# A graph-attention edge pass: one batch's work spread over three gathered batches, and the messages made ahead of the next batch's maxima

## The edit

`each_batch` hands a step six batches in place of four and takes seven instead of three of them out of the loop. In one step TensorE sums batch b, looks up b+1, folds and brings b+2 and spreads b+3. ScalarE in one step keeps the sums of b, weighs b+1, copies the maxima's source of b+3, and makes the one-hot rows of b+3 after that copy (before: those of b+3 in part ahead of the copy for b+2). VectorE merges b, makes arguments and messages of b+2, then the maxima of b+3, then the cells of b+4. `src_hot` and `cell_hot` get a second buffer. GpSimd waits for `looked` instead of `brought`. Masks are set at other places (`mask_chunks` becomes `mark_own` and `mark_others`, `mask_batch` is split), ScalarE's `fade` waits on a semaphore of its own, and SyncE's order follows the others. The core of the diff:

```diff
 def each_batch(eng, q, step):
 
-    with eng.Fori(0, BODIES) as k:
+    with eng.Fori(0, BODIES - 1) as k:
         for u in range(BUF):
-            step(*[Batch(q, k, u + n) for n in range(4)])
-    for u in range(TAIL):
-        step(*[Batch(q, BODIES, u + n) if u + n < TAIL else None for n in range(4)])
+            step(*[Batch(q, k, u + n) for n in range(6)])
+    for u in range(BUF + TAIL):
+        step(*[Batch(q, BODIES - 1, u + n) if u + n < BUF + TAIL else None for n in range(6)])
...
+        src_hot, cell_hot, rows_to = two("src_hot", [128, CB, 128], BF16), two("cell_hot", [128, CB, CELLS], BF16), sb("rows_to", [128, CB // 2, 128], BF16)
...
-                        pool.wait_ge(brought, OPEN + q * NBT + max(b - BUF + 2, 1))
+                        pool.wait_ge(looked, OPEN + q * NBT + max(b - BUF + 2, 1))
...
-                b0, b1 = [Batch(q, 0, u) for u in range(2)]
+                b0, b1, b2 = [Batch(q, 0, u) for u in range(3)]
+                spread_chunks(b0)
                 count(b0, 0)
                 count(b0, 1)
-                spread_chunks(b0)
+                fold_chunks(b0)
+                bring(b0)
+                look_up(b0)
                 count(b0, 2)
                 count(b0, 3)
-                fold_chunks(b0)
-                for k in range(UNITS):
-                    count(b1, k)
-
-                def step(b, nxt, after, later):
-                    bring(b)
-                    if nxt:
-                        spread_chunks(nxt)
-                    look_up(b)
-                    if after:
-                        count(after, 0)
-                        count(after, 1)
-                    if nxt:
-                        fold_chunks(nxt)
-                    if after:
-                        count(after, 2)
-                        count(after, 3)
+                spread_chunks(b1)
+                count(b1, 0)
+                count(b1, 1)
+                fold_chunks(b1)
+                count(b1, 2)
+                count(b1, 3)
+                bring(b1)
+                spread_chunks(b2)
+
+                def step(b, one, two, three, four, five):
                     sum_up(b)
+                    if one:
+                        look_up(one)
+                    if two:
+                        fold_chunks(two)
+                        count(two, 0)
+                        count(two, 1)
+                        bring(two)
+                    if three:
+                        spread_chunks(three)
+                    if two:
+                        count(two, 2)
+                        count(two, 3)
                     place_sums(b)
 
...
                 act.drain()
 
             def last_hots(b):
-                act.wait_ge(built, b.quarter(-1))
+                act.wait_ge(built, b.quarter(UNITS - 1 - 2 * UNITS))
+                act.wait_ge(last_ready, b.count(1))
                 for j in range(UC):
                     nc.scalar.activation(cells_to[:, j, :], cell_numbers[:], ACT.Abs, scale=-1.0, bias=now_cell[b.side][:, j:j + 1])
...
+                act.wait_ge(windows, OPEN + q + 1)
                 b0, b1, b2 = [Batch(q, 0, u) for u in range(3)]
-                bring_rows(b0)
-                row_hots(b0, 0)
                 copy_left(b0)
-                row_hots(b0, 1)
-                bring_rows(b1)
+                for b in (b0, b1):
+                    bring_rows(b)
+                    row_hots(b, 0)
+                    row_hots(b, 1)
                 lay(b0, 0)
                 lay(b0, 1)
-                row_hots(b1, 0)
+                copy_left(b1)
+                weigh(b0)
                 lay(b0, 2)
                 lay(b0, 3)
-                row_hots(b1, 1)
+                fade(b0)
                 bring_rows(b2)
+                row_hots(b2, 0)
+                row_hots(b2, 1)
+                last_hots(b2)
                 lay(b1, 0)
                 lay(b1, 1)
-                row_hots(b2, 0)
-                fade(b0)
+                copy_left(b2)
                 lay(b1, 2)
                 lay(b1, 3)
-                row_hots(b2, 1)
-                copy_left(b1)
-
-                def step(b, nxt, after, later):
-                    if after:
-                        last_hots(after)
-                        lay(after, 0)
-                        lay(after, 1)
-                    weigh(b)
-                    if later:
-                        bring_rows(later)
-                        row_hots(later, 0)
-                    if after:
-                        lay(after, 2)
-                        lay(after, 3)
-                    if nxt:
-                        fade(nxt)
+
+                def step(b, one, two, three, four, five):
                     keep_sums(b)
-                    if after:
-                        copy_left(after)
-                    if later:
-                        row_hots(later, 1)
+                    if one:
+                        weigh(one)
+                    if three:
+                        copy_left(three)
+                    if two:
+                        lay(two, 0)
+                        lay(two, 1)
+                    if one:
+                        fade(one)
+                    if three:
+                        bring_rows(three)
+                        row_hots(three, 0)
+                        row_hots(three, 1)
+                        last_hots(three)
+                    if two:
+                        lay(two, 2)
+                        lay(two, 3)
 
                 each_batch(act, q, step)
...
-                b0, b1 = [Batch(q, 0, u) for u in range(2)]
-                mask_chunks(b0)
+                b0, b1, b2, b3, b4 = [Batch(q, 0, u) for u in range(5)]
+                mark_own(b0)
+                mark_others(b0)
+                mask_batch(b0)
                 dve.wait_ge(cleared, 1)
-                mask_batch(b0)
                 for k in range(UNITS):
                     cell_hots(b0, k)
+                mark_own(b1)
+                mark_others(b1)
+                mask_batch(b1)
+                mark_sums(b0)
+                mark_sums(b1)
+                mark_places(b0)
                 chunk_tops(b0)
                 cell_hots(b1, 0)
+                batch_tops(b0)
+                spread_tops(b0)
+                arguments(b0)
                 cell_hots(b1, 1)
-                batch_tops(b0)
+                chunk_tops(b1)
+                messages(b0)
                 cell_hots(b1, 2)
                 cell_hots(b1, 3)
-                mask_chunks(b1)
-
-                def step(b, nxt, after, later):
-                    if after:
-                        cell_hots(after, 0)
-                    spread_tops(b)
-                    if nxt:
-                        mask_batch(nxt)
-                    if after:
-                        cell_hots(after, 1)
-                    if nxt:
-                        chunk_tops(nxt)
-                    arguments(b)
-                    if after:
-                        cell_hots(after, 2)
-                    messages(b)
-                    if nxt:
-                        batch_tops(nxt)
-                    if after:
-                        mask_chunks(after)
-                    merge(b, nxt)
-
-                each_batch(dve, q, step)
+                mark_own(b2)
+                mark_others(b2)
+                mask_batch(b2)
+                for k in range(UNITS - 1):
+                    cell_hots(b2, k)
+                mark_others(b3)
+                batch_tops(b1)
+
+                def window(was, b, one, two, three, four):
+                    if one:
+                        spread_tops(one)
+                    if two:
+                        chunk_tops(two)
+                    if was:
+                        merge(was)
+                    if one:
+                        arguments(one)
+                    if one:
+                        mark_places(one)
+                        messages(one)
+                    if two:
+                        batch_tops(two)
+                    if three:
+                        mark_own(three)
+                        mask_batch(three)
+                        for k in range(UNITS - 1):
+                            cell_hots(three, k)
+                    if two:
+                        mark_sums(two)
+                    if four:
+                        mark_others(four)
+
+                window(None, b0, b1, b2, b3, b4)
+                each_batch(dve, q, window)
```

More of the change, by code:

```diff
@@ L552, in _ @@
             open_counts(sp, windows, kept, near_ready, masks_ready, left_ready, spread, mx_ready, folded, top_ready, look_ready, fo_ready,
-                        brought, spots_ready, looked, arg_ready, ex_ready, ex_kept, msg_ready, summed, part_ready, placed, merged, last_ready)
-            for sem in (hot_ready, row_ready, built, laid):
-                sp.sem_inc(sem, UNITS)
```

(64 more changed lines are left out.)

38 lines of the change are left out of this document (18 added, 20 removed).

## What the kernel has to compute

```python
ft = (feat @ W).reshape(n, H, D)
a1 = jnp.einsum('nhd,hd->nh', ft, attn_l)
a2 = jnp.einsum('nhd,hd->nh', ft, attn_r)
e = jax.nn.leaky_relu(a1[src] + a2[dst], negative_slope=ALPHA)
m = jax.ops.segment_max(e, dst, num_segments=n)
ex = jnp.exp(e - m[dst])
s = jax.ops.segment_sum(ex, dst, num_segments=n)
alpha = ex / s[dst]
msg = ft[src] * alpha[:, :, None]
out = jax.ops.segment_sum(msg, dst, num_segments=n)
return jax.nn.elu(out.reshape(n, H * D))
```

## Where the time went without the edit

| what | value |
|---|---|
| median of 3 runs | 2189.32 us (2187.42 to 2189.52) |
| the profiled execution | 2187.46 us, its span 2185.6 us |
| granted TensorE clock, mean of the span | 0.84 |
| busy: TensorE / VectorE / ScalarE / GpSimd | 1560.4 / 1253.0 / 1030.1 / 1069.9 us |
| gathers of the edge pass, GpSimd | 806, the first at 62.5 us, the last at 1081.0 us |
| last merge of the edge pass ends | 1110.7 us |
| HBM read / written | 247.01 / 127.55 MB |

### Profiler output for the unedited kernel

The page is one execution under the profiler, slowest core; times in us unless marked ns, Lnnn a source line. Parts: engine busy times, 40 slices in busy tenths (PEclk is TensorE's granted clock), DMA queues, the critical chain, the costliest instruction groups (busy, mean ns, idle before and its releaser), DMA issues. The chain is left out here.

```text
span 2185.6 us, 37320 instructions
## 1 busy us (share of the span) xinstructions
PE 1560.4 (71%) x10023; PEld 1196.6 (55%) x10023; DVE 1253.0 (57%) x2638; ACT 1030.1 (47%) x2371; POOL 1069.9 (49%) x1178
## 2 busy tenths in 40 slices
PE   6367666666666667667635399668999872999966
PEld 5244443444344344434413388547999762888855
DVE  7888888888888888888766211173100364211115
ACT  3677777777777777777524144242000020232223
POOL 1577777777777777777607333312110046222221
PEclk9688888887888887887865699879999975999988
DMA  7466666666666666666532477544999523776743
GB/s 231 123 165 171 180 166 168 179 178 167 169 179 166 168 178 179 165 170 180 158 92 83 127 230 235 172 160 103 245 270 265 149 54 102 212 218 211 219 148 132
DMA packets 275020, 375.28 MB, mean 172 GB/s; under 512 B 64696, under 2 KB 213490, under 8 KB 274791
## 3 DMA queue, kind: packets, MB, share of 16 engines
q1 hardware_dynamic: 211648, 203.72, 33.6%
q0 software_dynamic: 50208, 141.48, 24.4%
q10 hardware_dynamic: 13078, 29.08, 3.9%
HBM read 247.01 MB, written 127.55 MB: 171 GB/s over the span
## 5 line engine op out<-in xcount | busy, mean ns | idle before, releaser
L546 POOL DMA_INDIRECT f_buf<-ftab,scol x806 | 769.0, 954 | 276.9 <-issue 245.1
L877 DVE TENSOR_TENSOR f_cell_hot<-ps,hots 128x1800 bf16<-128x1800 f32 x155 | 313.8, 2027 | 3.5 <-issue 3.5
L924 DVE TENSOR_TENSOR f_buf<-f_buf,ps 128x1024 f32<-128x1024 f32 x204 | 235.3, 1215 | 70.8 <-ACT ps L736 70.8
L763 ACT ACTIVATE f_rows_to<-iota,f_now_row 128x128 bf16<-128x128 f32 x816 | 249.4, 388 | 9.4 <-PE ps L657 8.5
L657 PE MATMUL ps<-f_cell_hot,f_src_hot 128*128 128x450 bf16 x816 | 200.5, 393 | 74.3 <-ACT f_stage L773 38.3
L684 PE MATMUL ps<-f_buf,f_hot_e 128*32 128x272 f32 x1632 | 137.1, 409 | 76.5 <-DVE f_buf L924 74.5
L657 PEld LDWEIGHTS ps<-f_cell_hot,f_src_hot 128*128 128x128 bf16 x816 | 86.5, 110 | 175.1 <-issue 123.8
L643 PE MATMUL ps<-ident,f_left 128*128 128x128 f32 x408 | 100.2, 427 | 109.7 <-ACT f_left L727 109.7
L1746 POOL DMA_INDIRECT ys<-y_y,y_to x68 | 66.5, 978 | 201.6 <-DVE y_y L1835 191.2
L643 PEld LDWEIGHTS ps<-ident,f_left 128*128 128x128 f32 x408 | 80.2, 224 | 115.0 <-issue 110.2
L1079 PE MATMUL ps<-g_loaded,nb_parts 128*128 128x216 f16 x1500 | 139.6, 256 | 0.2 <-DMA g_loaded<-counts 0.2
(11 more groups left out here) (432 smaller groups left out, 3073.3 us busy)
## 6 DMA issues: line engine op xcount, KB each, us to landing
y_wts<-in_L_ffn_w_dram SPq DMA_DIRECT2D x68, 512.0 KB, 3.9
xs<-zero_rows SPq DMA_DIRECT2D x33, 1032.0 KB, 23.2
counts<-f_stage SPq DMA_DIRECT2D x51, 450.0 KB
x_wts<-in_L_ffn_expert_w_dram SPq DMA_DIRECT2D x84, 256.0 KB, 3.4
xs<-zero_rows SPq DMA_DIRECT2D x51, 403.1 KB, 5.7
g_loaded<-counts ACTq DMA_DIRECT2D x10, 1350.0 KB, 15.0
f_buf<-ftab,scol POOLq DMA_INDIRECT x806
y_xr<-xs SPq DMA_DIRECT2D x34, 258.0 KB, 3.9
```

What stands on the lines that cost most here:

```text
L546: nc.gpsimd.indirect_dma_start(out=buf[u][:, j, :], out_offset=None, in_=s.ftab, in_offset=bass.IndirectOffsetOnAxis(ap=s.scol[:, b * CB + ...
L763: nc.scalar.activation(rows_to[:, j, :], s.iota[:], ACT.Abs, bias=now_row[b.side][:, half * n + j:half * n + j + 1])
L877: nc.vector.tensor_tensor(cell_hot[:, k * UC:(k + 1) * UC, :], bc(numbers, 1, UC), bc(now, 2, CELLS), ALU.is_equal).then_inc(last_ready if ...
L924: nc.vector.tensor_tensor(m, m, bc(ex[:, r:CB:QJ, :], 3, HD), ALU.mult).then_inc(msg_ready, 1)
```

## Expected

The prediction took GpSimd's gathers to bound the edge pass, so only its ends could move: 2189.3 - 5.3 (start wait) + 10 (longer end) + 1 (small waits) = 2195 us, range 2184 to 2206.

## Timing with the edit

The edit cost 0.51% of the run time.

The changed kernel took 2201.42 us in the median of 9 runs (2194.66 to 2203.85), the kernel before 2189.12 us beside it (10 runs, 2187.09 to 2193.03): 12.3 us slower by the medians. The ratio of the two kernels, which goes by the means, is 1.0051, interval 1.004 to 1.0062, or 11.2 us. The profiled execution of after took 2204.6 us, its span 2202.8 us.

The account below looks back on a forecast made before the run.

Parts of the forecast that it names:

- the gathers bound the pass: Edge pass: GpSimd's 806 gathers, one every 1.25 us, set the time; a batch of 16 takes 20.1 us.
- the steady state would not move: Middle of the edge pass: number and size of gathers stay, so it can't become faster; only the ends move.
- the 5.3 us wait at the start: GpSimd's one wait, until the first batch is brought, was expected to go: -5.3 us.
- the end would be longer by 8 to 12 us: Behind the last gather: ScalarE's late one-hots delay weighing and VectorE's work, partly hidden; 10 us likeliest.
- the last batch's one-hots: ScalarE at the pass's end: made behind that batch's copy, before the previous batch's weighing; 11.3 us, with drains about 12.
- The allowance of 1 us for small waits: Steady state: ScalarE now waits for the landing, yet the round still fits into 20.1 us; 1 us added.
- The strongest way to the other side: End of pass: one-hots fall beside VectorE's work, end unchanged, lost wait leaves 2184 us; faster by over 0.2% given 0.22.

## Looking back

### Why the prediction was right and where it was too small

**What happened.** The change made the kernel slower by 12.3 us in the median (2189.12 to 2201.42) and by 11.2 us in the mean (ratio 1.0051, interval 1.004 to 1.0062). The main cause, as the traces have it, is the end of the edge pass. From the start of the last batch's copy to the end of the last merge ("the stretch") it took 26.0 and 25.8 us in two profiles of before, and 40.9 and 41.3 us in two of after: 15 us more, of which an earlier end of the gathers takes back 4 to 5. The next stage so starts 10.8 and 10.3 us later. The remaining 1.5 to 2.2 us of the medians (0.4 to 0.9 of the means) are not explained.

**That the gathers bound the pass and the steady state would not move: right.** GpSimd's 806 gathers ran from 62.5 to 1081.0 us before and from 61.4 to 1077.7 after, with the same median of 949 ns and the same 0.30 us between them. No buffer and no look-up held them up in the steady state.

**That the 5.3 us wait at the start would go: nearly.** It went from 5.27 to 1.58 us. The forecast -5.3 was -3.7 in the wait. The third batch's gather still waits for the first batch, only for its look-up now.

**That the end would be longer by 8 to 12 us, 10 in the likeliest case: right in sign, too small, 14.9 measured.** This is the term that was mis-sized; with it 5 us of the 6 that the forecast fell short (2195 against 2201.4) are told. The prediction gave one reason: the last batch's one-hots, 12 us of ScalarE's work, would stand in front of the weighing of the last batch but one. Up to that batch's messages the end did grow by 8.8 us, but the reason is only part of it, so it is in part luck that this lies in the range. With those one-hots alone left out, the stretch fell from 40.9 to 38.1 us only. And counted from the last batch's chunk maxima, as the prediction did, the end grew by 9.6 us (22.7 to 32.3); it left out what stands between the copy and those maxima, where 3.3 us became 8.7, since VectorE was still busy. What the rows show instead is a lag in every round: ScalarE does the copy as soon as a gather lands, then all one-hots, then the weighing, 14.9 us behind the copy against 9.3 before. VectorE, which must make the messages before the next maxima, is held one round ahead of the end, and arrives late whether or not the last one-hots are there; it also has 5.9 us of the last batch's cells behind the landing, which it made ahead of it before. With half of ScalarE's one-hot rows moved in front of the copy in all steps, the weighing followed the copy by 10.6 us and the stretch was 36.6 us. How the lag divides between ScalarE's order and VectorE's cells was not tried.

**What the prediction had no term for: 2.9 us between the last two batches' messages.** TensorE now puts two counts, a placement and the sums between the last bring and the last look-up, and it is 6.1 us from the one to the other in place of 1.1. With the look-up put ahead of the counts the last messages came only 0.2 us sooner, as the sums that then came first ran at the lower clock (3.86 us in place of 2.04). So which part of that work costs the 2.9 us was not isolated.

**What the prediction had no term for either: the state's way through DRAM, most of the last 3.2 us.** With three batches in the work four merges stand behind the last landing, where there were two, and each loads rows that the one before has to store. In the kernel before the last such way hid behind the last messages. After, the store was issued at 1116.90, the load at 1118.83, and the merge began at 1121.00, 4.30 us idle. With the load put ahead of the store (the rows shared by both batches left out) the time from the last messages to the merge's end fell from 10.7 to 8.1 us, though in that run the next stage still started 45.6 us behind the last copy (45.4 with the change). Bringing the merge ahead instead gained nothing, since it waited for its own load. The Trainium skill, "DMA: Bandwidth & Descriptors", in "Latency and other measured facts", puts a DMA's fixed cost at about 2 us and calls the receipt of the write its dominant part; the trace agrees with the 2 us, with 1.93 us from store to load and 2.17 from load to merge, and no run here shows which part of them is the receipt.

**The allowance of 1 us for small waits** was not needed: behind the third batch no pause between two gathers was longer than 0.31 us. The gathers' own time scattered by more than the allowance, though. Less the long wait, first to last start took some 1.5 us more than before in the first pair of profiles and some 1.5 us less in the second.

**The strongest way to the other side**, that the one-hots fall beside VectorE's work and the end stays as long as before (2184 us), did not happen: the stretch grew by 15 us. But the two did overlap: without these 12 us it would have grown by 12.1 still.

**What stays open.** Two kernels with a shorter stretch, one with half of the one-hot rows in front of the copy (36.6 us) and one with the early load of state besides (33.9 us), had medians of 2200.7 and 2200.6 us, 1 us under the changed kernel's and not 4 to 7. In the second of them only 0.5 to 0.8 us of the further 2.7 reached the start of the next stage. In single profiles the stages behind the pass, whose code none of these kernels changes, took 1069.5 to 1079.5 us, so scatter of this size can hide it; that it does was not shown. A lower clock of TensorE behind the pass is not the reason: from 1130 us on the granted clocks of the changed kernel and of these two agree within 0.03 in each stretch of 100 to 200 us. So the place of the loss rests on where the traces put it, the reason for the lag on the experiments, and the one-to-one effect of the stretch on the whole is not shown.

### What to carry to other kernels

Where a queue of transfers sets the pace, a deeper pipeline can't speed the steady state; it buys slack that isn't needed and pays for it once behind the last transfer. Don't cost that tail as the work of the last batch alone: engines arrive late because of what they did a round ago. Read in the middle of the pass how far each engine stands behind the newest landing, and let it enter the end that late. Here the weighing's lag was 14.9 us in the middle and 14.7 at the end; in the kernel before, whose one-hots stood ahead of the copy, the middle overstates it (9.3 against 5.9). Then count the steps of every round that is still to be finished. And look for chains through DRAM between successive batches: they hide under other work in a shallow order and line up in the drain of a deep one.

### What the runs showed of the hardware

TensorE's clock made the order of work at the end count less than its sum. In the changed kernel TensorE was idle for 5.74 us before the last bring, and the view by stretches shows what came then (start:end, length, busy and count, granted clock as a share of 2.4 GHz, DMA share, GB/s):

```profile
1102.00:1104.00 2.00, 1.31 (x5) 0.50 0.04 2
1104.00:1106.00 2.00, 2.00 (x7) 0.50 0.44 114
```

At 0.50, which is 1.2 GHz, the eight matmuls of two counts took 3.16 us, against 1.70 us at 1095.25 us in the same trace, at a granted 1.00 (2.4 GHz). When the sums and the look-up were put ahead of those counts, the sums took 3.86 us in place of 2.04, the counts 1.70 us again, and the last messages came only 0.2 us sooner. The Trainium skill, "TensorE: Matmul & The Clock Gate", in "What's actually happening", tells of a gate with these two levels that falls to the lower when the engine has been idle; the trace agrees, with 0.50 behind the 5.74 us of idle time.

Two profiles of the kernel that makes half of its one-hot rows ahead of the copy had a lower granted clock between 500 and 1000 us (0.77 and 0.76 against 0.83 with the change), while their gathers kept their pace and their stretch was the shorter one. A lower clock on an engine that is off the critical path cost nothing that the traces show there.
